# Joining the visits of attention times V, and rearranging the side jobs around them, in a fused cross-attention and tree-FFN block

**Profile.** The page is one execution under the profiler, slowest core; times in us unless marked ns, Lnnn a source line. Parts: engine busy times, 40 slices in busy tenths (PEclk is TensorE's granted clock), DMA queues, the critical chain, the costliest instruction groups (busy, mean ns, idle before and its releaser), DMA issues.

```text
span 1022.6 us, 16094 instructions
## 1 busy us (share of the span) xinstructions
PE 970.6 (95%) x4828; PEld 621.2 (61%) x4828; DVE 612.4 (60%) x1068; ACT 524.4 (51%) x993; POOL 582.9 (57%) x281
## 2 busy tenths in 40 slices
PE   3999999999999999999999999999999999999885
PEld 2888888888874444564655555556565465555564
DVE  3644444534357767667586677676757677675252
ACT  5332223223312666487377558548737746755742
POOL 3211011101120889678678768967977876896832
PEclk9999999999998999999999999999999999999997
DMA  7775675667496356334454534463445353530021
GB/s 280 257 246 167 235 255 187 203 247 256 164 272 141 90 127 165 79 90 114 115 125 103 134 82 111 121 139 72 113 126 131 93 134 74 124 92 12 1 83 42
DMA packets 91683, 143.15 MB, mean 140 GB/s; under 512 B 8704, under 2 KB 26752, under 8 KB 91648
## 3 DMA queue, kind: packets, MB, share of 16 engines
q1 hardware_dynamic: 90624, 142.44, 49.6%
q10 hardware_dynamic: 1024, 0.26, 0.1%
HBM read 92.08 MB, written 50.33 MB: 139 GB/s over the span
## 4 chain that ended last, share of the span: by engine, by line
PE 84%; DVE 6%; ACT 5%; issue 3%; DMA 1%; ACTq 0%; POOL 0%; POOLq 0%; SPq 0%; DVEq 0%
PE bank L357 43%; PE bank L441 12%; PE bank L379 11%; PE bank L451 10%; PE bank L351 3%; PE bank L478 3%; DVE rowmax L873 2%; ACT raw L685 2%; DVE res L929 1%; DVE r_stats L934 1%; DMA x_in<-in_x 1%; PE bank L391 1%; DVE aT_lo L923 1%; ACT branch L730 1%; ACT branch L732 1%
## 5 line engine op out<-in xcount | busy, mean ns | idle before, releaser
L873 DVE TENSOR_REDUCE rowmax<-bank 128x1 f32<-128x512 f32 x512 | 334.4, 684 | 185.7 <-PE bank L379 184.2
L685 ACT ACTIVATE raw<-bank 128x512 f32<-128x512 f32 x512 | 285.9, 598 | 178.9 <-PE bank L441 177.3
L1098 POOL TENSOR_TENSOR pair_sum<-raw 128x2048 f32<-128x2048 f32 x64 | 293.9, 4592 | 121.6 <-ACT raw L685 120.9
L441 PE MATMUL bank<-q_stack,k_stack 97*128 97x512 f32 x512 | 227.6, 447 | 8.6 <-ACT raw L685 5.9
L379 PE MATMUL bank<-k_stack,q_stack 96*128 96x512 f32 x512 | 215.5, 422 | 8.6 <-DVE rowmax L873 8.5
L441 PEld LDWEIGHTS bank<-q_stack,k_stack 97*128 97x128 f32 x512 | 96.7, 190 | 154.8 <-ACT raw L685 119.1
L1069 POOL TENSOR_TENSOR cT_lo<-c_in,cT_hi 128x512 fp32r<-128x512 f32 x32 | 42.4, 1357 | 202.5 <-ACT cT_hi L639 202.5
L1103 POOL TENSOR_TENSOR pair_sum<-pair_sum 128x2048 f32<-128x2048 f32 x31 | 142.3, 4589 | 1.9
L451 PE MATMUL bank<-raw,v_sb 128*32 128x512 f32 x1024 | 138.1, 612 | 1.8 <-ACT raw L685 1.5
L379 PEld LDWEIGHTS bank<-k_stack,q_stack 96*128 96x128 f32 x512 | 97.6, 191 | 46.0 <-DVE rowmax L873 31.5
L1107 POOL TENSOR_TENSOR res<-res,g_bo 128x512 f32<-128x512 f32 x32 | 41.1, 1284 | 47.2 <-DMA res<-in_x 47.2
(11 more groups left out here) (122 smaller groups left out, 1563.1 us busy)
## 6 DMA issues: line engine op xcount, KB each, us to landing
q_stack<-qT_split SPq DMA_DIRECT2D x96, 256.0 KB, 4.1
k_stack<-kT_split SPq DMA_DIRECT2D x96, 256.0 KB, 6.2
x_in<-in_x SPq DMA_DIRECT2D x8, 1024.0 KB, 7.8
c_in<-in_ctxT SPq DMA_DIRECT2D x8, 1024.0 KB, 6.1
qT_split<-stage_hi SPq DMA_DIRECT2D x32, 256.0 KB, 5.5
qT_split<-stage_lo SPq DMA_DIRECT2D x32, 256.0 KB, 5.8
kT_split<-stage_hi SPq DMA_DIRECT2D x32, 256.0 KB, 3.7
kT_split<-stage_lo SPq DMA_DIRECT2D x32, 256.0 KB, 4.7
```

The source lines that it names most:

```text
L441: nc.tensor.matmul(bank_b[i % 2][:], k_stack[0:STACK + 1, c, i, j * P:(j + 1) * P], q_stack[0:STACK + 1, c, i, :], start=True, stop=True). ...
L685: nc.scalar.activation(prob[:, j, i * S:(i + 1) * S], bank_b[i % 2][:], ACT.Exp, scale=SCALE).then_inc(exp_done, 1)
L873: nc.vector.reduce_max(rowmax[:, c % 2, 4 * i + t:4 * i + t + 1], bank_a[t % 2][:], AX_X).then_inc(max_taken, 1)
L1098: nc.gpsimd.tensor_tensor(pair_sum[:, h, :], prob[:, 2 * h, :], prob[:, 2 * h + 1, :], ALU.add).then_inc(pair_ready, 1)
```

**Starting point.**

- median of 3 runs: 1024.63 us (1022.07 to 1026.35)
- profiled execution, its own time / span: 1024.34 us / 1022.6 us
- granted TensorE clock, mean: 0.99 of full
- busy: TensorE, VectorE, ScalarE, GpSimd: 95%, 60%, 51%, 57%
- chain that ended last: TensorE, VectorE, ScalarE: 84%, 6%, 5%

**Computes.**

```
h   = layernorm(x)
q   = h @ Wq.T + bq;  k = ctx @ Wk.T + bk;  v = ctx @ Wv.T + bv      # 16 heads of 32
a   = softmax(q k.T / sqrt(32)) v
x1  = x + tanh(g_xattn) * (a @ Wo.T + bo)
g   = sigmoid((layernorm(x1) @ ffn_Wq.T) @ routers.T)                 # 255 nodes of a binary tree
lp  = product of g or 1-g along each root-to-leaf path                # 256 leaves
out = x1 + tanh(g_ffn) * ((lp @ leaf_values) @ Wout.T + Wout_b)
```

**Modification.**

`prob_v` is no longer called in every tick: `prob_v_pair` multiplies two key tiles by V in one visit, every second tick. The denominators stand directly behind such a visit. Side jobs may stand after place 1 and after place 3 of a tick; the O projection of a token tile is split into two halves of six matmuls at two places. The steps of the sigmoid, the normalisations and the copies on ScalarE and VectorE move to other places, and all steps of the sigmoid and both trees of a batch element now come before the end of its iteration. The output bias times its gate is added to x in stage one, in one GpSimd operation of 2048 columns per batch element; the sum is stored to DRAM and loaded as the residual in stage two, and the next x is loaded later, behind that store. The leaf probabilities get two transposed buffers.

```diff
         w_in = {"q": [sb(f"wq_{s}", [P, KC, D], F32R, phase0) for s in ("hi", "lo")]}
         xnT = [sb(f"xnT_{s}", [P, KC, S], F32R, phase0) for s in ("hi", "lo")]
         x_in = sb("x_in", [P, NT, D], F32, phase0)
+        g_bo = sb("g_bo", [P, D], F32, phase0)
         xn = sb("xn", [P, NT, D], F32, phase0)
         w_in["k"] = [sb(f"wk_{s}", [P, KC, D], F32R, phase0) for s in ("hi", "lo")]
         c_in = sb("c_in", [P, KC, S], F32, phase0)
@@ -84,14 +85,14 @@
...
         SIDE = {
-            0: [("lt", 2, 0)],
-            1: [("max", 0, 0), ("y", 2, 0), ("lt", 2, 1)],
-            2: [("den", 0, 0), ("y", 2, 1)],
-            3: [("lt", 2, 2)],
-            4: [("y", 2, 2), ("lt", 2, 3)],
-            5: [("max", 0, 1), ("y", 2, 3), ("o", 1, 0)],
-            6: [("den", 0, 1), ("o", 1, 1)],
-            7: [("o", 1, 2), ("o", 1, 3)],
-            9: [("max", 0, 2)],
-            10: [("den", 0, 2), ("rt", 1, 0)],
-            11: [("z", 1, 0), ("rt", 1, 1)],
-            12: [("z", 1, 1), ("rt", 1, 2)],
-            13: [("max", 0, 3), ("z", 1, 2), ("rt", 1, 3)],
-            14: [("den", 0, 3), ("z", 1, 3)],
+            (0, 3): [("y", 2, 0), ("lt", 2, 2)],
+            (1, 3): [("y", 2, 1), ("lt", 2, 3)],
+            (2, 1): [("max", 0, 0), ("pv", 0, 0), ("den", 0, 0)],
+            (2, 3): [("y", 2, 2)],
+            (3, 1): [("y", 2, 3)],
+            (3, 3): [("o", 1, 0)],
+            (4, 1): [("pv", 0, 1)],
+            (4, 3): [("o_rest", 1, 0)],
+            (5, 1): [("o", 1, 1)],
+            (5, 3): [("o_rest", 1, 1)],
+            (6, 1): [("max", 0, 1), ("pv", 0, 2), ("den", 0, 1)],
+            (6, 3): [("o", 1, 2)],
+            (7, 1): [("o_rest", 1, 2)],
+            (7, 3): [("o", 1, 3)],
+            (8, 1): [("pv", 0, 3)],
+            (8, 3): [("o_rest", 1, 3)],
+            (9, 3): [("rt", 1, 0)],
+            (10, 1): [("max", 0, 2), ("pv", 0, 4), ("den", 0, 2)],
+            (10, 3): [("z", 1, 0), ("rt", 1, 1)],
+            (11, 3): [("z", 1, 1), ("rt", 1, 2)],
+            (12, 1): [("pv", 0, 5)],
+            (12, 3): [("z", 1, 2), ("rt", 1, 3)],
+            (13, 3): [("z", 1, 3)],
+            (14, 1): [("max", 0, 3), ("pv", 0, 6), ("den", 0, 3)],
+            (15, 3): [("lt", 1, 0), ("lt", 1, 1)],
+            (0, 1): [("pv", 1, 7)],
         }
...
-        SIGMOID_AT = {(13, 2): (1, 0, 0), (13, 4): (1, 0, 1), (14, 0): (1, 0, 2), (14, 1): (1, 0, 3),
-                      (15, 2): (1, 1, 0), (15, 3): (1, 1, 1), (0, 0): (2, 1, 2), (0, 1): (2, 1, 3)}
-        TAKE_SLOT = {"rt": 1, "lt": 1, "o": 1, "z": 0, "y": 1, "max": None, "den": None}
-        HI_ATTN_AT = ((0, 0), (4, 0), (8, 0), (12, 0))
-        LO_ATTN_AT = ((0, 2), (4, 2), (8, 2), (12, 2))
...
+        SIGMOID_AT = {(12, 1): (0, 0), (12, 3): (0, 1), (13, 0): (0, 2), (13, 2): (0, 3),
+                      (14, 0): (1, 0), (14, 2): (1, 1), (14, 3): (1, 2), (15, 1): (1, 3)}
+        NORMALISE_AT = {(2, 3): -1, (6, 3): 0, (10, 3): 1, (14, 3): 2}
+        HI_ATTN_AT = {(3, 0): -1, (9, 0): 0, (11, 0): 1, (15, 0): 2}
+        LO_ATTN_AT = {(3, 1): -1, (9, 1): 0, (11, 1): 1, (15, 1): 2}
...
+            def load_x(b, from_batch=None):
+                if from_batch is None:
+                    sp.wait_ge(xn_ready, NT)
+                else:
+                    sp.wait_ge(xb_stored, 16 * (from_batch + 1))
                 sp.dma_start(x_in[:], x[b].rearrange("(t p) d -> p t d", p=P)).then_inc(x_loaded, 16)
+            def store_xb(b, n):
+                sp.wait_ge(x_biased, n + 1)
+                sp.dma_start(xb_dram[b].rearrange("(t p) d -> p t d", p=P), x_in[:]).then_inc(xb_stored, 16)
...
-                    if n == "q" and has_second:
-                        load_x(b + 2)
+                    if n == "q":
+                        store_xb(b + 1 if has_next else 0, b)
+                    if n == "k" and has_next:
...
-                sp.dma_start(res[:, t, :], x[b, t * P:(t + 1) * P, :]).then_inc(res_loaded[t], 16)
+                sp.dma_start(res[:, t, :], xb_dram[b, t * P:(t + 1) * P, :]).then_inc(res_loaded[t], 16)
...
-                    if t == 2 and has_next:
-                        next_group(b, 0)
+                if has_next:
+                    next_group(b, 0)
...
+            def prob_v_pair(b, n):
+                for j in (n % 2 * 2, n % 2 * 2 + 1):
+                    prob_v(b, n // 2, j)
...
+            def project_part(dst, b, t, chunks):
+                for k in chunks:
+                    for n, (a, m) in enumerate(term_pairs()):
+                        last = nc.tensor.matmul(dst[:], aT[a][:, k, t * P:(t + 1) * P], wo[m][:, k, :],
+                                                start=k == 0 and n == 0, stop=k == KC - 1 and n == 2)
+                return last
             def project_out(b, t):
                 dst = take_bank("o", t, x1_ready, NT * b + t + 1)
                 pe.wait_ge(aT_lo_ready, GB * b + GB)
-                split_matmul(dst[:], lambda a, k: aT[a][:, k, t * P:(t + 1) * P],
-                             lambda m, k: wo[m][:, k, :], KC).then_inc(o_done, 1)
+                project_part(dst, b, t, (0, 1))
+            def project_rest(b, t):
+                project_part(turns.where["o", t], b, t, (2, 3)).then_inc(o_done, 1)
...
-                    if i == 1 and (u or back):
-                        prob_v(*group_of(b, u - 1), (j - 1) % NT)
-                for kind, ago, n in side_at(u, back, has_next):
-                    if kind == "max":
-                        transpose_max(*group_of(b, NT * (n + 1)))
-                    elif kind == "den":
-                        denominators(*group_of(b, NT * (n - 1)))
-                    else:
-                        side_jobs[kind](b - ago, n)
+                    for kind, ago, n in side_at(u, i, back, has_next):
+                        if kind == "max":
+                            transpose_max(*group_of(b, NT * (n + 1)))
+                        elif kind == "den":
+                            denominators(*group_of(b, NT * (n - 1)))
+                        else:
+                            side_jobs[kind](b - ago, n)
...
-            prob_v(last, GB - 1, NT - 1)
-            pe.wait_ge(lnden_done, GB * B - 1)
-            pe.wait_ge(z_taken, NT * last)
+            prob_v_pair(last, 2 * GB - 1)
+            pe.wait_ge(lpT_lo_ready, NT * (last - 1) + 2)
...
             for t in range(2):
-                end_transpose_lp(last - 1, t, END_LT_BANK[t])
-            for t in range(2):
-                end_leaf_out(last - 1, t, END_Y_BANK[t])
-            pe.wait_ge(lpT_lo_ready, NT * (last - 1) + 1)
+                leaf_out(last - 1, t, END_Y_BANK[t])
+                end_transpose_lp(last - 1, t + 2, END_LT_BANK[t + 2])
+            pe.wait_ge(aT_lo_ready, GB * B - 1)
             denominators(last, GB - 1, END_DEN_BANK, pairs=(0, 1))
             for t in range(2, NT):
-                end_transpose_lp(last - 1, t, END_LT_BANK[t])
-            for t in range(2, NT):
-                end_leaf_out(last - 1, t, END_Y_BANK[t])
+                leaf_out(last - 1, t, END_Y_BANK[t])
...
-            def end_evac_lp(b, t, src):
-                if b == last:
-                    act.wait_ge(y_done, 1 + NT * last)
-                evac_lt(b, t, src, end_lpT[0][:, t, 0:LC * P])
-            for step in range(2, 4):
-                sigmoid(last - 1, 1, step)
-            for t in range(2):
-                end_evac_lp(last - 1, t, END_LT_BANK[t])
-            hi_attn(last, GB - 2)
+            def end_evac_lp(t, src):
+                evac_lt(last, t, src, end_lpT[0][:, t, 0:LC * P])
+            for t in range(2, NT):
+                evac_lt(last - 1, t, END_LT_BANK[t], None)
             invert_denominators(last, GB - 1, END_DEN_BANK)
-            for t in range(2, NT):
-                end_evac_lp(last - 1, t, END_LT_BANK[t])
             hi_attn(last, GB - 1)
...
+            def bias_x(b, first=False):
+                if first:
+                    pool.wait_ge(consts_set, 3)
+                if isinstance(b, int) and b == B - 1:
+                    pool.wait_ge(x_loaded, 16 * (B + 1))
+                else:
+                    pool.wait_ge(xn_ready, NT * b + 2 * NT)
+                nc.gpsimd.tensor_tensor(x_in[:], x_in[:], g_bo[:].unsqueeze(1).to_broadcast([P, NT, D]),
+                                        ALU.add).then_inc(x_biased, 1)
             weight_lo("q", 0)
             batch(0)
             weight_lo("v", 2)
-            with pool.Fori(1, B) as b:
+            bias_x(0, first=True)
+            with pool.Fori(1, B - 1) as b:
                 batch(b)
+                bias_x(b)
+            batch(B - 1)
+            bias_x(B - 1)
...
-                pool.wait_ge(res_loaded[t], 16 * b + 16)
-                nc.gpsimd.tensor_tensor(res[:, t, :], res[:, t, :], g_bo[:], ALU.add).then_inc(res_biased, 1)
             def tree(b, h):
                 tiles = slice(2 * h, 2 * h + 2)
```

(118 more changed lines are left out.)

85 lines of the change are left out of this document (37 added, 48 removed).

**After the run.** New time over old: 1.0235, so slower.

The changed kernel takes 1048.60 us (median of 4 runs, 1048.12 to 1050.18) against 1025.41 us before (median of 4): 1.0235 times as long, 95% interval 1.0208 to 1.0261. The profiled execution took 1048.31 us, its span is 1046.4 us. The change was forecast to save 13 us and costs 23.

The account below looks back on a forecast made before the run. The prediction took TensorE to set the pace in stage two, busy 98.1 us of 100. Its terms, -24 + 12 + 3 - 4 = -13 us, gave 1012 us, range 997 to 1030.

Parts of the forecast that it names:

- The saving per joint: In stage two, one visit fewer saves about 0.20 us at its edges, perhaps 0.15 us of ramp; 24 us for 95 joints.
- the first: In stage two TensorE sets the pace, busy 98.1 us of 100 at full clock, so time is saved between kinds of work.
- ScalarE's waits: In ScalarE's dense ticks late in the iteration, waits mostly overlap with TensorE's wait for the trees; 3 us added.
- the strongest way to slower: Long TensorE blocks, then four to six score pairs, leave ScalarE and VectorE behind: 4 us an iteration, 1034 us; slower: chance 0.17.
- The wait of 12 us for the tree: Before an iteration's last transposes, TensorE waits about 1.7 us for GpSimd's pair and tree in seven iterations, 12 us.
- Stage one: A mostly idle GpSimd takes the addition, with one more megabyte per batch at DMA share 0.64 to 0.74: no change.
- The end: Before the last projections, sigmoid steps, a tree and bias additions of 1.28 us fall away: 4 us saved.

**Why the prediction was wrong.**

The main cause of the 23 us is the joining of the visits to V, which was to save them. (A tick is one key tile of four heads, with a place for each head; a visit is the stretch in which TensorE multiplies by V or sums denominators between scores; a joint is one visit fewer.) Joined visits alone, put into the kernel before with nothing else changed, cost 31.1 us (1055.39 against 1024.29). Single visits, put back into the changed kernel, gave back 16.1 us (1032.47 against 1048.60), and putting them back in ticks 11 to 15 and 0 alone gave back 18.3 us (1030.33). The 5 to 8 us that are left then are not taken apart by a run.

- **The saving per joint was there.** The prediction took 24 us for 95 joints, 19 at the edges and up to 33 with the ramps. The trace shows 1.86 us for two key tiles where single visits take 1.00 each, denominators behind a visit at 0.85 us (2.71 less 1.86) where they took 1.00, and 0.20 us of edges: 0.34 us a joint, 32 us in all. The matmul work did get shorter.
- **The step that failed is the first: that TensorE, busy 98.1 us of 100, sets the pace, so that what is taken from it is saved.** A pair of score tiles takes TensorE 0.47 us, but ScalarE 0.55 us for the exponential and VectorE 0.64 us for the maximum (1.29 us for two). A tick of four pairs is 1.9 us for TensorE and 2.6 us for VectorE, and ScalarE has 2.2 us of exponentials beside its other steps. The V visit in every tick (1.2 us with its edges) was what gave them that time. Joined, every other tick has no visit; where no other job stands in it either, TensorE meets its two banks full. The spare time that the other engines get during the 1.9 us of a joined visit is of no use to them, because with two banks each they run dry in it (ScalarE idle 1.61 us, then late). The gaps between scores grew from 54 to 94 us in stage two, although the 0.10 us that a score costs more behind a visit fell away 95 times: some 50 us more of standing against the 32 us saved. That two banks are the limit is argued from these rows; no run had more.
- **ScalarE's waits were taken as 3 us.** The prediction argued that the waits of ScalarE's dense ticks would overlap with a wait for the tree. The listed waits of TensorE in stage two rose from 14.7 to 36.6 us; those for exponentials alone rose by 24 us (5.9 to 30.0). Over seven iterations they are 9.0 us in tick 11, 4.5 in tick 13 and 12.0 in tick 15, after 0.6, 0.0 and 0.0. The sentence on the strongest way to slower described exactly this and priced it at 4 us an iteration; the score gaps grew by 5 us an iteration, and by 6 without the edges. It was given a chance of 0.17 because the waits of the profile before (never over 0.7 us) were read as slack, when they said only that the spacing just sufficed.
- **The wait of 12 us for the tree did not come.** No wait for the tree is listed in stage two. In the iteration looked at, the tree was done 7.8 us behind tick 13 (724.08 to 731.83 us), not the 8.6 us reckoned; but TensorE, held up by ScalarE in tick 15, reached the transposes only at 733.95 us, 9.9 us behind tick 13 and not 7. ScalarE's waits covered the one that was feared.
- **The clock was left out of the sum.** In stage two TensorE was granted 1.2 GHz instead of 2.4 for 44 us after the change and for 10 us before (7 of them at the very start of the stage). Behind that start it fell each time after a row of short waits, at ticks 9 to 12 and at the turn of the iteration. With stage two otherwise alike, 14 us more at half clock made it 4.4 us longer (the changed kernel without the additions in stage one, against the changed kernel), so some 0.3 us for each; by that estimate the 34 us cost about 11 us. The repeated runs of each kernel bear it out roughly: by their times and mean clocks a microsecond more at half clock goes with 0.2 to 0.6 us more time, but in the changed kernel itself with 0.1. Unlike the waits, the half clock stayed when the visits were made single again (42 us); by the same estimate that costs some 10 us, enough for the 8 us by which that kernel is still behind the one before, but this is argued and not shown by a run. Why before almost never fell to half clock behind its own waits in tick 9 (7.6 us, against 7.7 us after) is open.
- **Stage one was called free; whether it was is open.** The first exponential came 5.0 us later. With the additions left out altogether it came 3.1 us earlier again, but the median of four runs was no shorter (1048.40 us); at a like clock the runs were shorter by 0.2 to 4.6 us. And in the kernel before with the visits joined, whose stage one is untouched, it came 3.5 us later as well (326.3 against 322.8 us).
- **The end** gained 0.9 us (57.4 to 56.4 us from the last exponential), not 4; the kernel before with nothing but the visits joined took 56.0 us there, so even the 0.9 us is not shown to come from the change to the end.

The sum, from the two traces: +5.0 ahead of stage two, +40 in gaps between scores there (with what the scores behind the visits that are gone no longer cost taken off), -13 in the visits and denominators (160 to 147 us, half clock included), -7 left over, which holds the edges ahead of the 95 visits that are gone (95 x 0.1 us) and small differences, -0.9 in the end: +24 us.

ScalarE's rearranged steps matter less than the joints. With three of the four sigmoid steps cut short, the kernel took 1037.61 us, 11 us less than the changed one. Moved under the visits instead, with no work left out, they made it 6 us slower (1054.57 us), because what must follow the visit, the reciprocal of the denominators and the next exponential, stood behind them in ScalarE's program and started 1.2 us later.

The Trainium skill, page "TensorE: Matmul & The Clock Gate", section "A second HAM failure mode: psum-queue depth-cycling", tells of a kernel in which brief idle moments between groups of matmuls, while it goes round its PSUM banks, keep throwing the clock back. The trace agrees in kind: the longest wait in stage two of the changed kernel is 1.2 us, and the clock fell behind rows of such waits.

**What to carry to other kernels.**

When one engine shows 98% busy and its consumers 60 to 70%, compute the pace per unit of work before taking work off the busy one: here a pair of scores costs 0.47 us on TensorE and 0.64 us on VectorE, and only the work in between hid it. With rings of two banks, the even spacing of that work was worth more than the 0.34 us that a joint saves (31 us lost for 64 joints in the kernel before); join visits only where enough other work of TensorE stands in the place that becomes empty. Work moved "into the idle time" of an engine that runs its program in order must leave first place to what the waiting engine needs next.

**What the runs showed of the hardware that was not expected.**

- Matmuls on 32 columns of the array that follow each other over a change of key tile or of operand lose nothing: 16 records take 1.86 us, 24 with the denominators 2.71 us, against 1.00 us for 8, while coming from full-width matmuls and going back costs 0.10 us each way and some 0.14 us of the visit's own.
- The granted clock fell to 1.2 GHz behind rows of waits of 0.2 to 1.2 us each, with TensorE at work for 3.66 of 5.30 us, and not only behind long idle times. The changed kernel without the additions in stage one ran in 1043.67 us at a mean clock of 0.975 and in 1048.4 us at 0.968; the changed kernel itself took 1048.31 us at 0.974 and 1048.88 us at 0.967.
